# A ViT layer with a routed FFN on one core: two tiles' second LayerNorm placed before the last pair's softmax quotient, two output projections moved behind the first MLP block, and four matmuls that nobody reads

## The chip, the cores and the metric

The kernel runs on one core of one Trainium2 chip. The metric is the device time of one execution in microseconds (us); the time of a kernel is the median of several executions. Engines are named as in the profile: PE (TensorE, matmuls), PEld (its weight loads), DVE (VectorE), ACT (ScalarE), POOL (GpSimd), SP (the engine that issues most DMAs).

## The reference

Sixteen images of 3x96x96 are cut into 36 patches each, so there are 576 tokens of width 256. Everything is float32.

```python
h = patches(x) @ W_tok                                   # 576 x 768 @ 768 x 256
q, k, v = split(LN1(h) @ Wqkv + bqkv); q, k = rope(q), rope(k)
a = softmax(causal(q k^T / 4)) v                         # 16 heads of 16, 36 tokens per image
x2 = h + a @ Wo + bo
m = gelu(LN2(x2) @ W1 + b1) @ W2 + b2                    # 256 -> 1024 -> 256
h = LN(h + x2 + m)
e = argmax(h @ Wr + br); g = softmax(h @ Wr + br)[e]     # 8 experts, top 1
h = LN(h + g * (gelu(h @ W1[e] + b1[e]) @ W2[e] + b2[e]))
```

## The kernel before

The 576 tokens are five tiles `i` of 128 rows (the last has 64), `TILES`, `NT = 5`. The program is written by hand, one instruction stream per engine, with semaphores between them; the order inside a stream is the order of the code. The stages, one after the other, are: patch embedding, LN1 and QKV, attention, output projection and second LayerNorm, MLP, third LayerNorm and routing, and then eight expert blocks in rounds of four slots.

Attention goes over eight pairs of images (`PAIRS = 8`). A pair `p` holds 72 tokens. DVE subtracts the row maximum (`soft_in(p)`, lines 968 and 969), ACT takes the exponent (line 1218), PE transposes the probabilities (`turn_probs(p)`, line 620), ACT copies them (line 1225), PE multiplies by the values and by ones (`values(p)`, lines 636 and 641), and DVE divides: `soft_out(p)` is a reciprocal of the sums (line 976) and a multiply (line 977) that writes the pair's 72 columns of `oT` and counts `oT_ready` up. `oT` and `nT` are the same buffer.

`out_proj(i)` on PE (line 655) multiplies tile `i` of `oT` by `Wo` into PSUM bank `i`. It waits until all the pairs are divided that the tile needs: 2, 4, 6, 8 and 8 pairs for the tiles 0 to 4. One `pe.matmul` in float32 is two PE passes in the trace, so one `out_proj` is four.

`add_x2(i)` on DVE adds the residual (line 984), counts `x2_ready` up, and takes the tile's mean and variance (lines 888 and 889). `normalise(1, x2, lo, hi)` takes the inverse root of the variances of the tiles `lo` to `hi - 1` in nine small operations in a row (lines 342 to 352) and then writes each normalised tile (line 898), counting `nrm_ready[1]` up.

`transpose_tile(1, i)` on PE (line 504) transposes a normalised tile into bank 5 or 6 (`pay` in the rows is the buffer that the normalised tiles stand in); `affine_T(1, i)` on ACT (line 1186) applies gain and bias on the way to `nT` and counts `nT_ready[1]` up.

The MLP's first half goes over two parts of the tokens (`PARTS`: 0 to 255, 256 to 575) and in each over eight blocks of 128 hidden columns; block `q` (0 to 15) is written to bank `q % 4` (line 693) and goes through Gelu on ACT (line 1245). Part 0 needs the tiles 0 and 1 only. Blocks 0 to 3 wait until the bank has been read by `add_x2` (`x2_ready`), and the tiles 2, 3 and 4 are transposed in front of the blocks 4, 5 and 6. The second half of the MLP is line 712.

SP issues the loads of the first seven experts' weights (line 424, 2 MB each) as soon as the last `values` is done. `keep_busy(n)` issues `n` matmuls of 128x256 whose result nobody reads; the kernel before has it at three places of the routing (line 727).

Of the kernel before, what the change touches and what calls it, by code (L numbers as in the profile page):

```python
# [32 lines left out]
P = 128  # L33
# [4 lines left out]
NT = len(TILES)  # L38
# [4 lines left out]
PAIRS = IMGS // 2  # L43
# [83 lines left out]
def tower(nc, xT_d, tokw_d, wqkv_d, wo_d, w1_d, w2_d, we_d, wr_d, rows_d, cols_d, eb_d, const_d, out_d):  # L127
    ctx = ExitStack()
    with ctx:
        def sb(name, shape, dt=F32):  # L130
            return ctx.enter_context(nc.sbuf_tensor(name, shape, dt))

        def sem(name):
            return ctx.enter_context(nc.semaphore(name))

        lay, cw = const_layout()
        const = sb("const", [P, cw])

        def cst(name):
            return const[:, lay[name][0]:lay[name][1]]  # L140

        ident = cst("ident")
# [11 lines left out]
        def carve(n):  # L154
            at[0] += n
            assert at[0] <= (E - RES) * EXP_W
            return early[:, at[0] - n:at[0]]
# [24 lines left out]
        x2 = carve(NT * D).rearrange("p (i c) -> p i c", i=NT)  # L182
# [63 lines left out]
        bank = [score[b // 2][:, (b % 2) * 512:(b % 2 + 1) * 512] for b in range(4)]  # L246
# [40 lines left out]
        pT_ready = sem("pT_ready")  # L287
        av_mm = sem("av_mm")
        oT_ready = sem("oT_ready")
# [203 lines left out]

        @block.tensor
        def _(pe):
            def transpose_tile(l, i):

                t0, n = TILES[i]
                b = bank[(1 if l == 2 else 5) + i % 2]
                pe.wait_ge(nrm_ready[l], i + 1)  # L500
                if i >= 2:
                    pe.wait_ge(nT_ready[l], i - 1)
                for k in range(KT):
                    last = pe.transpose(b[:, k * P:k * P + n], nrm[l][0:n, i, k * P:(k + 1) * P], ident[0:n, 0:n])  # L504
                last.then_inc(nT_mm[l], 1)
# [51 lines left out]
            def turn_qk(i):  # L557
# [10 lines left out]
                last.then_inc(qkT_mm, 1)  # L568

            transpose_tile(0, 1)  # L570
            for i in range(NT):
                project_qk(i)
# [38 lines left out]
            def turn_probs(p):  # L611
                pe.wait_ge(prob_ready, p + 1)
                if p >= 1:
                    pe.wait_ge(pT_ready, p)
                else:
                    pe.wait_ge(nT_ready[0], NT)
                    pe.wait_ge(qT_ready, NT)
                    pe.wait_ge(km_ready, NT)
                for g in range(HP):
                    last = pe.transpose(bank45[0:HG * SEQ, g * P:(g + 1) * P],  # L620
                                        prob[:, p % 2, g * HG * SEQ:(g + 1) * HG * SEQ], ident)
                last.then_inc(pT_mm, 1)

            def values(p):
                b = bank[6 + p % 2]
                pe.wait_ge(pT_ready, p + 1)
                pe.wait_ge(vb_ready, p + 1)
                if p == 0:
                    pe.wait_ge(vt_ready, NT)
                if p >= 2:  # L630
                    pe.wait_ge(oT_ready, p - 1)
                same = cst("vmask")[0:HG * SEQ, 0:VW]
                for t in range(KT):
                    for im in range(2):
                        for g in range(4):
                            pe.matmul(b[g * VW:(g + 1) * VW, t * PW + im * SEQ:t * PW + (im + 1) * SEQ],
                                      vb[0:HG * SEQ, 2 * p + im, 4 * t + g, :],
                                      pT[0:HG * SEQ, p % 2, 4 * t + g, im * SEQ:(im + 1) * SEQ],
                                      start=True, stop=True)
                    for g in range(4):  # L640
                        last = pe.matmul(b[g * VW:(g + 1) * VW, (KT + t) * PW:(KT + t + 1) * PW], same,
                                         pT[0:HG * SEQ, p % 2, 4 * t + g, :], start=True, stop=True)
                last.then_inc(av_mm, 1)

            def out_proj(i):

                t0, n = TILES[i]
                if i == 0:
                    pe.wait_ge(mlp_in, 64)
                    pe.wait_ge(dif_ready, PAIRS)  # L650
                if i == 3:
                    pe.wait_ge(pT_ready, PAIRS)
                pe.wait_ge(oT_ready, -(-(t0 + n) // (2 * SEQ)))
                for k in range(KT):
                    last = pe.matmul(bank[i][0:n, 0:D], oT[:, k, t0:t0 + n], wo[:, k, :],
                                     start=(k == 0), stop=(k == KT - 1))
                last.then_inc(wo_mm, 1)
# [13 lines left out]
            values(PAIRS - 2)  # L671
            turn_probs(PAIRS - 1)
            out_proj(0)
            values(PAIRS - 1)
            for i in range(1, NT):
                out_proj(i)
            pe.wait_ge(oT_ready, PAIRS)
            transpose_tile(1, 0)
            transpose_tile(1, 1)

            for s, (h0, h1) in enumerate(PARTS):
                pe.wait_ge(nT_ready[1], -(-h1 // P))
                for j in range(FT):
                    q = s * FT + j

                    if q < 4:
                        pe.wait_ge(x2_ready, q + 1)
                    if FT - 1 - LATE <= q < FT - 1:
                        transpose_tile(1, NT - FT + 1 + q)
                    if q >= 4:  # L690
                        pe.wait_ge(hid_ready, q - 3)
                    for k in range(KT):
                        last = pe.matmul(bank[q % 4][:, 0:h1 - h0], w1[:, k, j * P:(j + 1) * P],  # L693
                                         nT[:, k, h0:h1], start=(k == 0), stop=(k == KT - 1))
                    last.then_inc(up_mm, 1)

            for i, (t0, n) in enumerate(TILES):
# [5 lines left out]
                if i == NT - 1:  # L703
# [4 lines left out]
                              start=True, stop=False, skip_group_check=True)  # L708
                for j in range(FT):
# [3 lines left out]
                                     start=(j < step), stop=(j >= FT - step))  # L713
# [3 lines left out]
            def logits(i):  # L717
# [3 lines left out]
                    last = pe.matmul(bank[3][0:n, i * LW:(i + 1) * LW], nT[:, k, t0:t0 + n], wr[:, k, :],  # L721
                                     start=False, stop=(k == KT - 1), skip_group_check=True)
                return last

            def keep_busy(n):
                for _ in range(n):
                    pe.matmul(bank[7][:, 0:2 * P], ident, const[:, 0:2 * P], start=True, stop=True)

            transpose_tile(2, 0)
            for i in range(1, NT):  # L730
# [9 lines left out]
            def up_bias(r, lo=0, hi=GP):  # L740
                for s in range(lo, hi):
                    if r:
                        pe.wait_ge(eh_ready[s], r)
                    for g in range(GP):
# [11 lines left out]
                      start=True, stop=False, skip_group_check=True)  # L756
            for j in range(NT):
# [3 lines left out]
                                 start=False, stop=(j == NT - 1), skip_group_check=True)  # L761
# [109 lines left out]
        def _(v):  # L871
# [13 lines left out]
            def stats(src, i):  # L885
                n = TILES[i][1]
                seen[0] += 1
                link(v.bn_stats(bst[0:n, i, :], src[0:n, i, :]))  # L888
                v.bn_aggr(mv[0:n, i, :], bst[0:n, i, :]).then_inc(stat_ready, 1)

            def normalise(l, src, lo, hi):

                v.wait_ge(stat_ready, seen[0])
                vh, y, a, b = (nw[:, j, lo:hi] for j in range(4))
                inverse_root(v, link, vh, y, a, b, mv[:, lo:hi, 1])
                for i in range(lo, hi):
                    n = TILES[i][1]
                    v.tensor_scalar(nrm[l][0:n, i, 0:D], src[0:n, i, :], mv[0:n, i, 0:1], nw[0:n, 1, i:i + 1],  # L898
                                    ALU.subtract, ALU.mult).then_inc(nrm_ready[l], 1)
# [41 lines left out]
            for lo, hi in ((0, 1), (1, 3), (3, NT)):  # L941
                for i in range(lo, hi):
                    if i == NT - 1:
                        n = TILES[i][1]
# [28 lines left out]
            def soft_out(p):  # L973
                v.wait_ge(av_mm, p + 1)
                b = bank[6 + p % 2]
                link(v.reciprocal(rinv[:, p % 2, :], b[:, KT * PW:2 * KT * PW]))  # L976
                v.tensor_tensor(oT[:, :, p * PW:(p + 1) * PW], b[:, 0:KT * PW].rearrange("p (t n) -> p t n", t=KT),
                                rinv[:, p % 2, :].rearrange("p (t n) -> p t n", t=KT), ALU.mult).then_inc(oT_ready, 1)

            def add_x2(i):  # L980
                n = TILES[i][1]
                v.wait_ge(wo_mm, i + 1)
                v.wait_ge(mid_ready, i + 1)
                v.tensor_tensor(x2[0:n, i, :], bank[i][0:n, 0:D], mid[0:n, i, :], ALU.add).then_inc(x2_ready, 1)
                v.wait_ge(x2_ready, i + 1)
                stats(x2, i)
# [3 lines left out]
            for p in range(1, PAIRS + 2):  # L990
                if p < PAIRS:
                    soft_in(p)
                if p == PAIRS + 1:
                    add_x2(0)
                if p >= 2:
                    soft_out(p - 2)
            add_x2(1)
            normalise(1, x2, 0, 2)
            for i in range(2, NT):
                add_x2(i)  # L1000
            normalise(1, x2, 2, NT)
# [9 lines left out]
            for lo, hi in ((0, 2), *((i, i + 1) for i in range(2, NT))):  # L1011
                for i in range(lo, hi):
                    n = TILES[i][1]
# [416 lines left out]
```

## Time and profile before

| | us |
|---|---|
| median of three executions | 178.16 |
| lowest and highest of the three | 176.96, 179.31 |
| the profiled execution, device time | 176.35 |
| its span, first to last instruction | 174.4 |
| PE busy / DVE busy in the span | 150.0 / 114.3 |

The span is what the trace shows; the device time of the same execution is 1.95 us more, before the first instruction and after the last. In the trace each row of the timeline has a start and a duration in us; a row with xN merges N instructions and its duration goes to the end of the last. Matmuls overlap: the next one starts before the one before it has ended, so a stream is counted from start to start.

### The profile page before, as it was taken

How to read it: one execution, taken by the hardware profiler on the slowest of the kernel's cores; microseconds unless marked ns; L12 is line 12 of the kernel's file. 1: busy time of each engine (PE TensorE's matmuls, PEld its weight loads, DVE VectorE, ACT ScalarE, POOL GpSimd, SP SyncE). 2: the span in 40 equal slices, each digit the busy share in tenths (PEclk: the TensorE clock that was granted, in tenths of full speed). 3: DMA queues.
4: the chain of work that ended last, by engine and by line, in shares of the span. 5: the costliest groups of instructions: out<-in, count | busy, mean ns of one | idle time of the engine just before them, and what ended most of it. 6: DMA issues, size and time to landing. Idle time of an engine off the chain costs nothing.

```text
span 174.4 us, 4750 instructions
## 1 busy us (share of the span) xinstructions
PE 150.0 (86%) x1918; PEld 103.2 (59%) x1918; DVE 114.3 (66%) x343; ACT 56.4 (32%) x127; POOL 55.7 (32%) x59
## 2 busy tenths in 40 slices
PE   0999999567888896899999998699999999999910
PEld 0878555245667673787788866475665555555800
DVE  0018899989599998897014886965919283645660
ACT  2002434347454511784410014566303040312000
POOL 1002059887099800089700000024340120202022
PEclk9999999999999999999999999999999999999996
DMA  5999803302600129999999990405999999997000
GB/s 158 324 404 421 340 30 91 103 4 43 144 4 6 30 59 406 425 428 428 436 428 428 425 381 15 134 6 162 394 315 413 418 423 417 417 417 300 9 25 17
DMA packets 9291, 42.85 MB, mean 246 GB/s; under 512 B 1478, under 2 KB 4553, under 8 KB 6194
## 3 DMA queue, kind: packets, MB, share of 16 engines
q1 hardware_dynamic: 8690, 41.13, 60.2%
q0 software_dynamic: 576, 1.38, 2.5%
q8 instruction: 17, 0.28, 0.7%
q14 instruction: 8, 0.07, 0.1%
HBM read 40.73 MB, written 1.97 MB: 245 GB/s over the span
## 4 chain that ended last, share of the span: by engine, by line
PE 58%; DVE 30%; issue 5%; ACT 2%; DMA 2%; POOL 1%; SPq 0%; POOLq 0%; DVEq 0%
PE bank L822 12%; PE bank L803 12%; PE bank L693 9%; PE bank L712 8%; PE bank L512 6%; DVE scr L928 4%; DVE rinv L976 3%; DVE expert_w L969 3%; DVE mx L968 3%; PE bank L779 2%; DVE bst L888 2%; DMA expert_w<-tokw_in 2%; PE bank L745 1%; PE bank L770 1%; DVE expert_w L937 1%
## 5 line engine op out<-in xcount | busy, mean ns | idle before, releaser
L822 PE MATMUL bank<-expert_w,scr 128*32 128x256 f32 x384 | 22.4, 379 | 0.0
L803 PE MATMUL bank<-expert_w,scr 128*32 128x256 f32 x352 | 20.1, 380 | 0.0
L1360 POOL DMA_INDIRECT scr<-token_rows,tidi x6 | 6.8, 1125 | 36.9 <-DVE tidi L1081 36.0
L1262 ACT ACTIVATE scr<-bank 128x256 f32<-128x256 f32 x24 | 9.0, 383 | 27.4 <-PE bank L803 25.7
L693 PE MATMUL bank<-nT,expert_w 128*128 128x256 f32 (+1 forms) x64 | 16.4, 409 | 1.3 <-ACT nT L1186 1.3
L512 PE MATMUL bank<-expert_w 128*128 128x256 f32 (+1 forms) x60 | 14.0, 417 | 4.0 <-DMA expert_w<-tokw_in 4.0
L822 PEld LDWEIGHTS bank<-expert_w,scr 128*32 128x32 f32 x384 | 12.9, 110 | 7.6 <-DMA expert_w<-we_in 0.4
L1376 POOL DMA_INDIRECT out<-res,eti x6 | 6.0, 992 | 35.7 <-DVE res L1148 35.7
L712 PE MATMUL bank<-w,scr 128*128 128x256 f32 (+1 forms) x80 | 15.9, 380 | 0.0
L803 PEld LDWEIGHTS bank<-expert_w,scr 128*32 128x32 f32 x352 | 10.6, 110 | 7.5 <-ACT scr L1266 0.2
L512 PEld LDWEIGHTS bank<-expert_w 128*128 128x128 f32 (+1 forms) x60 | 10.7, 198 | 6.6 <-DMA expert_w<-tokw_in 4.0
L693 PEld LDWEIGHTS bank<-nT,expert_w 128*128 128x128 f32 x64 | 11.8, 190 | 4.7 <-ACT nT L1186 1.6
L712 PEld LDWEIGHTS bank<-w,scr 128*128 128x128 f32 (+1 forms) x80 | 13.2, 179 | 2.2
L1137 DVE SCALAR_TENSOR_TENSOR res<-bank,scr 128x256 f32<-128x256 f32 x6 | 2.9, 483 | 17.2 <-PE bank L822 17.2
L1186 ACT ACTIVATE nT<-bank,cols 128x128 f32<-128x128 f32 (+1 forms) x20 | 7.7, 444 | 12.9 <-PE bank L504 12.9
L1338 POOL TENSOR_TENSOR expert_w<-expert_w,const 72x512 f32<-72x512 f32 x8 | 10.0, 1274 | 5.7 <-DMA expert_w<-v_scratch 5.7
L620 PE MATMUL bank<-const,expert_w 128*72 128x128 f32 x64 | 8.5, 276 | 3.0 <-ACT expert_w L1218 2.2
L1323 POOL TENSOR_TENSOR scr<-scr,const 128x512 f32<-128x512 f32 (+1 forms) x5 | 7.7, 1537 | 9.5 <-DVE scr L908 9.4
L1245 ACT ACTIVATE scr<-bank,cols 128x256 f32<-128x256 f32 (+1 forms) x16 | 8.0, 501 | 6.2 <-PE bank L693 6.2
L1354 POOL TENSOR_TENSOR res<-res,expert_w 128x256 f32<-128x256 f32 (+1 forms) x5 | 5.3, 1060 | 14.2 <-DVE pay L898 14.2
L1016 DVE TENSOR_TENSOR mid<-bank,res 128x256 f32<-128x256 f32 (+1 forms) x5 | 2.1, 420 | 11.7 <-PE bank L712 11.7
L888 DVE BATCH_NORM_STATS2 bst<-res 128x6 f32<-128x256 f32 (+1 forms) x5 | 2.1, 423 | 11.3 <-ACT res L1177 11.3
(165 smaller groups left out, 286.1 us busy)
## 6 DMA issues: line engine op xcount, KB each, us to landing
expert_w<-we_in SPq DMA_DIRECT2D x8, 2048.0 KB, 19.8
expert_w<-we_in SPq DMA_DIRECT2D x14, 1024.0 KB, 11.3
expert_w<-xT_in SPq DMA_DIRECT2D x6, 288.0 KB, 4.0
expert_w<-w_in SPq DMA_DIRECT2D x1, 1024.0 KB, 10.4
w<-w_in SPq DMA_DIRECT2D x1, 1024.0 KB, 12.0
expert_w<-tokw_in SPq DMA_DIRECT2D x6, 128.0 KB, 4.3
expert_w<-wqkv_in SPq DMA_DIRECT2D x1, 768.0 KB, 8.5
const<-consts_in SPq DMA_DIRECT2D x1, 765.0 KB, 6.0
```

The lines of the kernel that those rows point to most:

```text
L512: last = pe.matmul(bank[i][at:at + n, 0:D], xT[:, k, t0:t0 + n], tokw[:, k, :], start=(k < step), stop=(k >= PATCH_K - step))
L620: last = pe.transpose(bank45[0:HG * SEQ, g * P:(g + 1) * P], prob[:, p % 2, g * HG * SEQ:(g + 1) * HG * SEQ], ident)
L693: last = pe.matmul(bank[q % 4][:, 0:h1 - h0], w1[:, k, j * P:(j + 1) * P], nT[:, k, h0:h1], start=(k == 0), stop=(k == KT - 1))
L712: last = pe.matmul(bank[(4 + i) % 8][at:at + n, 0:D], hidT[:, j, t0:t0 + n], w2[:, j, :], start=(j < step), stop=(j >= FT - step))
L803: last = pe.matmul(bank[s][g * SL:(g + 1) * SL, 0:FG], xeT[:, r % 2, k, s * SL:(s + 1) * SL], w1_of(e, g, k) if r < RF else spare_w1_of(e, ...
L822: last = pe.matmul(y[s * SL:(s + 1) * SL, 0:D], ehT[:, r % 2, s, j * SL:(j + 1) * SL], w2_of(place(r, s), j) if r < RF else spare_w2_of(pl ...
L928: last = v.tensor_tensor(s4[:, :, a, :], q4[:, :, 1 - a, :], sn[:, :, a, :].broadcast_to((n, 2 * H, HD // 2)), ALU.mult)
L1186: last = a.activation(nT[:, k, t0:t0 + n], bank[5 + i % 2][:, k * P:k * P + n], ACT.Identity, scale=cols[:, g * KT + k:g * KT + k + 1], bi ...
L1245: a.activation(hidT[:, j, h0:h1], bank[q % 4][:, 0:h1 - h0], ACT.Gelu, bias=cols[:, 4 * KT + j:4 * KT + j + 1]).then_inc(hid_ready, 1)
L1262: a.activation(eh[:, s, :], bank[s][:, 0:FG], ACT.Gelu).then_inc(eh_ready[s], 1)
L1323: g.tensor_tensor(ropec[0:n, i % 2, :].rearrange("p (h c) -> p h c", c=HD), qk[0:n, i % 2, :].rearrange("p (h c) -> p h c", c=HD), cs, ALU ...
L1338: g.tensor_tensor(vb[0:R, 2 * p:2 * p + 2, :, :].rearrange("p i g c -> p i (g c)"), vrep[0:R, 2 * p:2 * p + 2, :], vm, ALU.mult)\
```

## The change

On PE, `out_proj(1)` goes in front of the last `values`, `out_proj(2)` stays behind it, and `out_proj(3)` and `out_proj(4)` go behind block 0 of the MLP. Three matmuls without a reader go in front of the transposes of the tiles 0 and 1 (into bank 5, so the stream waits for `pT_ready` as well), and one behind them (into bank 4). The wait for all eight pairs in front of the transposes becomes one for seven. On DVE, `add_x2(1)` and `normalise(1, x2, 0, 2)` go in front of `soft_out(7)`. No other instruction is added or removed; `keep_busy` gets a bank as its argument and is defined further up.

```diff
+            def keep_busy(n, b=7):
+                for _ in range(n):
+                    pe.matmul(bank[b][:, 0:2 * P], ident, const[:, 0:2 * P], start=True, stop=True)
...
             out_proj(0)
+            out_proj(1)
             values(PAIRS - 1)
-            for i in range(1, NT):
-                out_proj(i)
-            pe.wait_ge(oT_ready, PAIRS)
+            out_proj(2)
+            pe.wait_ge(oT_ready, PAIRS - 1)
+            pe.wait_ge(pT_ready, PAIRS)
+            keep_busy(3, 5)
             transpose_tile(1, 0)
             transpose_tile(1, 1)
+            keep_busy(1, 4)
 
             for s, (h0, h1) in enumerate(PARTS):
                 pe.wait_ge(nT_ready[1], -(-h1 // P))
                 for j in range(FT):
                     q = s * FT + j
 
+                    if q == 1:
+                        out_proj(NT - 2)
+                        out_proj(NT - 1)
                     if q < 4:
                         pe.wait_ge(x2_ready, q + 1)
...
                 if p == PAIRS + 1:
                     add_x2(0)
+                    add_x2(1)
+                    normalise(1, x2, 0, 2)
                 if p >= 2:
                     soft_out(p - 2)
-            add_x2(1)
-            normalise(1, x2, 0, 2)
             for i in range(2, NT):
                 add_x2(i)
             normalise(1, x2, 2, NT)
```

How PE's stream stands from the first output projection to the first transposed tile of the MLP. The kernel before (655 is `out_proj`, 636 and 641 are `values(7)`, 504 a transposed tile, 693 an MLP block; bank01 is the banks 0 and 1 together):

```order
L655 MATMUL bank01<-wo,nT 128x256 x2
L636 MATMUL bank67<-scr,expert_w 32x36 x8
L641 MATMUL bank67<-scr,const 32x72 x4
L636 MATMUL bank67<-scr,expert_w 32x36 x8
L641 MATMUL bank67<-scr,const 32x72 x4
L655 MATMUL bank01<-wo,nT 128x256 x2
L655 MATMUL bank23<-wo,nT 128x256 x4
L655 MATMUL bank45<-wo,nT 64x256 x2
L504 MATMUL bank45<-const,pay 128x128 x2
L504 MATMUL bank67<-const,pay 128x128 x2
L693 MATMUL bank01<-nT,expert_w 128x256 x4
L693 MATMUL bank23<-nT,expert_w 128x256 x4
```

The changed kernel from the end of `values(7)` on, where the same lines are numbered 645 (`values`), 659 (`out_proj`), 508 (transposes) and 703 (MLP), and 498 is the matmul without a reader:

```order
L645 MATMUL bank67<-scr,const 32x72 x4
L659 MATMUL bank23<-wo,nT 128x256 x2
L498 MATMUL bank45<-const 128x256 x3
L508 MATMUL bank45<-const,pay 128x128 x2
L508 MATMUL bank67<-const,pay 128x128 x2
L498 MATMUL bank45<-const 128x256
L703 MATMUL bank01<-nT,expert_w 128x256 x2
L659 MATMUL bank23<-wo,nT 128x256 x2
L659 MATMUL bank45<-wo,nT 64x256 x2
L703 MATMUL bank01<-nT,expert_w 128x256 x2
L703 MATMUL bank23<-nT,expert_w 128x256 x4
L508 MATMUL bank45<-const,pay 128x128 x2
```

The projections of the tiles 3 and 4 have moved from ahead of the first transposes to between the MLP's blocks 0 and 1.

How DVE's stream stands at the same place. The kernel before (984, 888 and 889 are `add_x2`; 976 and 977 are `soft_out(7)`; 345 is the first operation of the inverse root):

```order
L984 TENSOR_TENSOR expert_w<-bank01,mid 128x256
L888 BN_STATS bst<-expert_w 128x6
L889 BN_AGGR mv<-bst 128x2
L976 RECIPROCAL rinv<-bank67 128x144
L977 TENSOR_TENSOR nT<-bank67,rinv 128x2x72
L984 TENSOR_TENSOR expert_w<-bank01,mid 128x256
L888 BN_STATS bst<-expert_w 128x6
L889 BN_AGGR mv<-bst 128x2
L345 TENSOR_SCALAR nw<-mv 128x2
```

The changed kernel, from the end of the same root on (904 writes a normalised tile, 982 and 983 are `soft_out(7)`, 990, 894 and 895 are `add_x2` of the tiles 2 and 3):

```order
L352 SCALAR_TENSOR_TENSOR nw<-nw 128x2
L904 TENSOR_SCALAR pay<-expert_w,mv,nw 128x256 x2
L982 RECIPROCAL rinv<-bank67 128x144
L983 TENSOR_TENSOR nT<-bank67,rinv 128x2x72
L990 TENSOR_TENSOR expert_w<-bank23,mid 128x256
L894 BN_STATS bst<-expert_w 128x6
L895 BN_AGGR mv<-bst 128x2
L990 TENSOR_TENSOR expert_w<-bank23,mid 128x256
```

The quotient of the last pair has moved behind the two normalised tiles; the tiles 2 to 4 follow it as before.

## Rows read from the trace of the kernel before

**Rows 1.** The page: the chain that ended last, by engine and by line
```profile
PE 58%; DVE 30%; issue 5%; ACT 2%; DMA 2%; POOL 1%; SPq 0%; POOLq 0%; DVEq 0%
```

**Rows 2.** Stretches: engines' busy time, then granted PE clock, DMA share, GB/s
```profile
core 0: us, PE busy (x) PEld busy (x) DVE busy (x) ACT busy (x) POOL busy (x), PEclk, DMA share, GB/s
66.00:68.00 2.00, 1.44 (x7) 0.49 (x5) 1.65 (x10) 0.00 (x0) 0.00 (x0) 1.00 0.96 401
68.00:70.00 2.00, 0.67 (x4) 0.40 (x4) 1.93 (x6) 0.99 (x3) 0.00 (x0) 1.00 0.96 410
90.00:100.00 10.00, 10.00 (x48) 8.81 (x47) 6.14 (x26) 0.00 (x0) 0.00 (x0) 1.00 1.01 431
105.00:106.00 1.00, 1.00 (x11) 0.93 (x9) 0.86 (x5) 0.67 (x2) 0.00 (x0) 1.00 0.04 16
171.00:172.00 1.00, 0.00 (x0) 0.00 (x0) 0.00 (x0) 0.00 (x0) 0.36 (x1) 0.50 0.05 20
```

**Rows 3.** Timeline of PE: start, duration, what, idle time before and its releaser
```profile
60.83 1.07 PE L620 MATMUL bank<-const,expert_w 128*72 128x128 f32 x8 [0.24 <-ACT expert_w L1218]
61.73 1.03 PE L655 MATMUL bank<-wo,nT 128*128 128x256 f32 x4
62.69 0.34 PE L636 MATMUL bank<-scr,expert_w 72*32 72x36 f32 x16
63.34 4.10 PE L655 MATMUL bank<-wo,nT 128*128 128x256 f32 x16
68.56 0.67 PE L504 MATMUL bank<-const,pay 128*128 128x128 f32 x4 [1.12 <-DVE pay L898]
70.57 3.72 PE L693 MATMUL bank<-nT,expert_w 128*128 128x256 f32 x16 [1.33 <-ACT nT L1186]
74.12 0.38 PE L504 MATMUL bank<-const,pay 128*128 128x128 f32 x2
76.65 10.61 PE L693 MATMUL bank<-nT,expert_w 128*128 128x256 f32 x40
```

**Rows 4.** Timeline of PE in narrow stretches: single passes
```profile
62.38 0.38 PE L655 MATMUL bank<-wo,nT 128*128 128x256 f32 x1
70.89 0.38 PE L693 MATMUL bank<-nT,expert_w 128*128 128x256 f32 x1
73.91 0.38 PE L693 MATMUL bank<-nT,expert_w 128*128 128x256 f32 x1
```

**Rows 5.** Timeline of DVE
```profile
62.80 0.42 DVE L984 TENSOR_TENSOR expert_w<-bank,mid 128x256 f32<-128x256 f32 x1
63.82 1.03 DVE L976 RECIPROCAL rinv<-bank 128x144 f32<-128x144 f32 x1
64.88 0.31 DVE L977 TENSOR_TENSOR nT<-bank,rinv 128x144 f32<-128x144 f32 x1
65.10 0.41 DVE L984 TENSOR_TENSOR expert_w<-bank,mid 128x256 f32<-128x256 f32 x1
66.23 0.17 DVE L345 TENSOR_SCALAR nw<-mv 128x2 f32<-128x2 f32 x1
68.00 0.74 DVE L898 TENSOR_SCALAR pay<-expert_w,mv,nw 128x256 f32<-128x256 f32 x2
69.67 0.41 DVE L984 TENSOR_TENSOR expert_w<-bank,mid 128x256 f32<-128x256 f32 x1
70.67 0.40 DVE L984 TENSOR_TENSOR expert_w<-bank,mid 64x256 f32<-64x256 f32 x1
71.76 0.17 DVE L345 TENSOR_SCALAR nw<-mv 128x3 f32<-128x3 f32 x1
73.55 1.05 DVE L898 TENSOR_SCALAR pay<-expert_w,mv,nw 128x256 f32<-128x256 f32 x3
```

**Rows 6.** Timeline of ACT
```profile
69.01 1.50 ACT L1186 ACTIVATE nT<-bank,cols 128x128 f32<-128x128 f32 x4 [6.43 <-PE bank L504]
70.53 1.28 ACT L1245 ACT_TABLE_LOAD   x1
```

**Rows 7.** The chain that ended last: the first expert block
```profile
116.90 3.51 PE bank L803 x64
```

More of the change, by code:

```diff
@@ L723, in logits @@
                 return last
-            def keep_busy(n):
-                for _ in range(n):
-                    pe.matmul(bank[7][:, 0:2 * P], ident, const[:, 0:2 * P], start=True, stop=True)
             transpose_tile(2, 0)
```

## The prediction

> **What bounds the kernel now.** I began with the chain that ended last: PE holds 58% of it and DVE 30% [rows 1], so the question is at each place which of the two is late. Around the change I then read the stretches. In 66 to 70 us PE is busy for 1.44 and 0.67 us out of two times 2.00, while DVE has 1.65 and 1.93 [rows 2]: here DVE is late, and PE waits. From 90 to 100 us PE is busy all of the time [rows 2], and the timeline shows its MLP blocks without a gap from 70.57 us on [rows 3]. So whatever moves the start of PE's stream in the MLP, or holds it up inside, moves the end. The timeline of PE names two waits: 1.12 us for the first normalised tile, and 1.33 us, after the transposes, for ACT's two tiles of `nT` [rows 3]. Those 2.45 us, 1.4% of the time, are all that this place has to give. The granted clock is 1.00 throughout it [rows 2].
>
> **Part 1: DVE's new order.** Between `add_x2(0)` and `add_x2(1)` stands the quotient of pair 7: `add_x2(1)` starts at 65.10 us, the quotient at 63.82 [rows 5]. Without it, `add_x2(1)` can start at 63.82, if its projection is done. That was moved too: `out_proj(0)` starts at 61.73, its fourth and last pass at 62.38, so a pass takes (62.38 - 61.73) / 3 = 0.217 us [rows 3, 4], and DVE starts on the result 0.42 us after the last pass starts (62.80, rows 5). `out_proj(1)` right behind it has its last pass at 61.73 + 7 x 0.217 = 63.25, and DVE could start at 63.67: in time. So everything down to the transposes goes 1.28 us earlier: the normalised tiles from 68.00 to 66.72 [rows 5], the transposes from 68.56 to 67.28, ACT's tiles from 69.01 to 67.73 [rows 6], block 0 of the MLP from 70.57 to 69.29 [rows 3]. Gain so far 1.28 us.
>
> **Part 2: what PE does in front of that.** After `out_proj(1)` (ends its stream at 63.47) come `values(7)`, 63.34 - 62.69 = 0.65 us [rows 3], `out_proj(2)`, 4 x 0.217 = 0.87, and three unread matmuls, six passes or 1.30 us: to 66.3, ahead of the transposes at 67.28. The fourth unread matmul, 0.43 us, starts when the four transposes are through (67.28 + 0.67 = 67.95, rows 3) and is over by 68.4, ahead of 69.29. So the four cost nothing: PE's own waits hide them. Without that cover they would cost at most 8 x 0.217 = 1.74 us; less than nothing only by way of the clock (a rival below). The added wait on `pT_ready` is for ACT's last copy, which `values(7)` waited for already: nothing. `values(7)` ends 0.87 us later, since `out_proj(1)` stands before it; that holds back `soft_out(7)`, which DVE now reaches later still (67.38), and the loads of the expert weights. These load until shortly before 105 us (DMA share 0.04 there, rows 2) and are first read at 116.90 [rows 7]: some 11 us of cover, cost nothing.
>
> **Part 3: the two projections inside the MLP.** They are no longer in PE's waiting time but in its full stream: 8 passes x 0.217 = 1.74 us. Block 0, from 69.29, takes 0.32 for its first pass (70.57 to 70.89, rows 3, 4) and 3 x 0.217 for the others: to 70.26. `out_proj(3)` needs the last quotient, which DVE has by 67.38 + (64.88 - 63.82) + 0.31 = 68.75 [rows 5]: no wait. The two run to 72.00, and the blocks 1 to 3 to 72.00 + 12 x 0.217 = 74.61. Before, PE was there at 74.12 [rows 3], its last pass having started at 73.91 [rows 4]. So by PE's stream alone the change loses 1.74 - 1.28 = 0.46, with rounding 0.49 us.
>
> **Part 4: the wait that comes new.** In front of block 4 stands the transpose of tile 2, and tile 2 is normalised together with the tiles 3 and 4. Before, the third row of L984 in question, `add_x2(4)`, started at 70.67, the root at 71.76, the normalised tiles at 73.55 [rows 5]; the first of the three was there some 0.42 later (the two tiles of 68.00 to 68.74 and the transposes at 68.56 give the lag: 0.56 us from the start of L898 to the transpose, rows 3, 5), so tile 2 could go at 74.11, and PE came at 74.12: no slack at all. Now `out_proj(3)` has its last pass at 70.26 + 3 x 0.217 = 70.91, DVE takes it up 0.42 later, at 71.33, instead of at 69.67. From there the durations are as before: `add_x2(4)` 1.00 later, 72.33 (`out_proj(4)`, last pass 71.78, allows 72.20); the root 1.09 later, 73.42; the tiles 1.79 later, 75.21; the transpose 0.56 later, 75.77. PE has been ready since 74.61 and waits 1.16 us. Behind the waiting transpose stands all of PE's stream, and for that all the rest waits.
>
> A rule of the Trainium skill bears on this step. Row first: PE stood idle for 0.24 us until 60.83, for the probabilities of pair 7, and `out_proj(0)`, whose pairs had long been divided, came only behind them, at 61.73 [rows 3]. "TensorE: Matmul & The Clock Gate", section "Step-by-step: what each phase is for", says that weight loads may be pulled ahead but matmuls stay in program order; the trace agrees. Were it otherwise, `out_proj(3)` could run at 68.8 in the wait before block 0, and DVE would not be late.
>
> **The sum.** Tile 2's transpose goes from 74.12 to 75.77: +1.65 us, made of -1.28 (earlier start), +1.74 (projections in the stream), +0.03 rounding and +1.16 (new wait). Behind it PE is without a gap (40 passes of blocks in 10.61 us from 76.65, rows 3), so nothing takes it back: POOL's and SP's work on the same tiles only shifts with it. The profiled execution took 176.35 us, and would take 178.0. The median of the runs shown is 178.16, 1.81 above it, and the three lie between 176.96 and 179.31; I add the difference to the median: 178.16 + 1.65 = 179.8 us, 0.9% more. The new wait is the uncertain term: at its least it is nothing (DVE in time, sum +0.49), at its most PE stands still for the whole shift of DVE, 71.33 - 69.67 = 1.66. I take 1.16, from the rows. A measurement of this kernel can tell about 2%, 3.56 us, from no change; this is inside.
>
> **Rivals.**
> *DVE is not late* (tile 2 is ready when PE comes): +0.49, 178.65 us. For it speaks that the lag of 0.42 from matmul to DVE is one instance; against it that 1.16 us would have to be found in a chain whose every link has a duration here.
>
> *The early start is kept* (faster): PE's two projections fall into time that it would have waited in anyway behind block 0, for instance for the Gelu, whose table load ends at 71.81 [rows 6]. Then the start decides: 178.16 - 1.28 = 176.9. It needs at least 1.74 us of idle PE in blocks 1 to 7; the rows show none, so this decides only if the matmul record misses a gap.
>
> *The clock.* The median lies 1.81 us above the profiled run. If that were a lower granted clock after PE's thin stretch from 67.4 to 70.6, which the profiled run did not have, the unread matmuls would prevent it: 178.16 - 1.81 + 1.65 = 178.0. For it: after the last matmul the granted clock does fall, to 0.50, and it reads so at 171 us [rows 2]. Against it: in the thin stretch it read 1.00. The same page of the Trainium skill, section "What's actually happening", says that the half clock is the resting state and activity lifts it, with which the row at 171 us agrees; of the thin stretch it settles nothing.
>
> *The clock falls in the changed kernel* (slower by over 2%): the new wait of 1.16 us comes soon after a stretch with only 0.67 + 0.43 us of work in some 3 us. Half clock doubles a pass to 0.43; it would take 1.9 / 0.217, some nine passes at half clock, to pass the 2%, and the sixteen passes of blocks 4 to 7 would give 178.16 + 1.65 + 3.5 = 183.3. Against it: before, the same place was emptier and kept 1.00.
>
> **How the numbers follow.** Forecast 0.62; DVE not late 0.12; the clock of before cured 0.14; early start kept 0.07; clock lost 0.05. The forecast's own range is 179.8 with the spread of the three runs, 1.2 each way: 178.6 to 181.0. Down to 177.2 it takes in the two cases at 178 and 178.65 with most of their spread; up to 181.3 a longer wait. Faster by over 2% (below 174.6) no mechanism gives: 0.02. Slower by over 2% (above 181.7): the lost clock and the forecast's upper tail, 0.07. Within: 0.91.
>
> **What would show it.** In the changed profile: `soft_out(7)` behind the two normalised tiles; block 0 of the MLP 1.28 us earlier, at about 69.3; eight passes of the projections at 70.3 to 72.0; then PE idle for about 1.2 us in front of tile 2's transpose at 75.8, released by DVE's normalised tile; MLP and all behind it some 1.6 us later. I am wrong if PE does not wait there, if block 0 starts no earlier, or if the granted clock differs from 1.00 between 66 and 100 us.

## The result, and the profile after

The changed kernel took 179.72 us (median of 21 executions, 178.20 to 184.17) against 177.22 us for the kernel before (21 executions beside them, 175.84 to 181.10). The ratio is 1.0121 with a 95% interval of 1.0097 to 1.0145: 2.1 us slower (1.7 to 2.6), inside the 2% that count as no change. Predicted were 179.8 us, 1.65 us more than before. The ratio leaves out executions over 1.5% longer than the fastest of their kernel (six of the changed kernel's 21, in five of which the mean granted clock was 0.965 to 0.969); the profiled one is one of these five, so its span (180.1 us) is longer than that of a typical execution, and its times are read here only up to the MLP, where its clock is 1.00 (2.4 GHz). The medians of all the executions differ by 2.50 us.

In the timeline of PE of the changed kernel, the lines 659, 508, 703 and 498 are the projections, the transposes, the MLP blocks and the unread matmuls (start, duration, what, idle time before and its releaser):

```profile
61.96 1.89 PE L659 MATMUL bank<-wo,nT 128*128 128x256 f32 x8
64.43 1.13 PE L659 MATMUL bank<-wo,nT 128*128 128x256 f32 x4
65.40 1.46 PE L498 MATMUL bank<-const 128*128 128x256 f32 x6
67.41 0.77 PE L508 MATMUL bank<-const,pay 128*128 128x128 f32 x4 [0.55 <-DVE pay L904]
68.01 0.60 PE L498 MATMUL bank<-const 128*128 128x256 f32 x2
69.44 1.13 PE L703 MATMUL bank<-nT,expert_w 128*128 128x256 f32 x4 [0.84 <-ACT nT L1192]
70.41 2.03 PE L659 MATMUL bank<-wo,nT 128*128 128x256 f32 x8
72.37 2.86 PE L703 MATMUL bank<-nT,expert_w 128*128 128x256 f32 x12
75.85 0.44 PE L508 MATMUL bank<-const,pay 128*128 128x128 f32 x2 [0.62 <-DVE pay L904]
76.13 1.03 PE L703 MATMUL bank<-nT,expert_w 128*128 128x256 f32 x4
```

This execution has its first projection 0.23 us later than that of before (61.73, rows 3), so times are compared from there. The two waits of before, 1.12 and 1.33 us [rows 3], are now 0.55 and 0.84; without the unread matmuls, which fill the rest, they are 1.94 and 1.34 (e2). Block 0 comes after 69.44 - 61.96 = 7.48 us instead of 8.84. And there is a third wait, of 0.62 us, in front of tile 2's transpose, released by DVE's line 904: the new one. The same place on DVE (990 is a tile's sum, 904 the normalised tiles, 1022 the first sum of the third LayerNorm, which reads the MLP's first finished tile):

```profile
64.05 0.40 DVE L990 TENSOR_TENSOR expert_w<-bank,mid 128x256 f32<-128x256 f32 x1
66.94 0.74 DVE L904 TENSOR_SCALAR pay<-expert_w,mv,nw 128x256 f32<-128x256 f32 x2
67.59 1.05 DVE L982 RECIPROCAL rinv<-bank 128x144 f32<-128x144 f32 x1
71.47 0.42 DVE L990 TENSOR_TENSOR expert_w<-bank,mid 128x256 f32<-128x256 f32 x1 [1.48 <-PE bank L659]
72.50 0.40 DVE L990 TENSOR_TENSOR expert_w<-bank,mid 64x256 f32<-64x256 f32 x1
75.39 1.05 DVE L904 TENSOR_SCALAR pay<-expert_w,mv,nw 128x256 f32<-128x256 f32 x3
92.53 0.42 DVE L1022 TENSOR_TENSOR mid<-bank,res 128x256 f32<-128x256 f32 x1 [8.95 <-PE bank L722]
```

DVE, which had no idle time here before [rows 5], now waits 1.48 us for tile 3's projection. That projection stands behind block 0 on PE, and the DVE work behind it is what PE waits for next. The first sum of the third LayerNorm stands at 92.53 - 61.96 = 30.57 us from the first projection; before, it stood at 90.75 - 61.73 = 29.02:

```profile
90.75 0.42 DVE L1016 TENSOR_TENSOR mid<-bank,res 128x256 f32<-128x256 f32 x1 [9.01 <-PE bank L712]
```

So up to the end of the MLP the change loses 1.55 us. I call this span, from the first projection to the first sum of the third LayerNorm, the stage; it was the same to 0.01 us in all profiles of one order of this place whose clock held (before 29.02 and 29.03, changed 30.57, 30.57 and 30.58), which makes it a sharper measure than the time.

### The profile page after: what moved, and what is told of

The parts are those of the page before. It is cut to its first block, busy times and chain, and to the rows that moved or that the text cites. A ratio compares the mean times of both kernels' runs of the same rounds, so it can differ in the third digit from the quotient of the medians.

```text
span 180.1 us, 4766 instructions
## 1 busy us (share of the span) xinstructions
PE 154.9 (86%) x1926; PEld 106.1 (59%) x1926; DVE 114.3 (63%) x343; ACT 56.8 (32%) x127; POOL 55.4 (31%) x59
## 4 chain that ended last, share of the span: by engine, by line
PE 56%; DVE 30%; issue 5%; DMA 4%; ACT 2%; POOL 1%; SPq 0%; POOLq 0%; DVEq 0%
PE bank L809 13%; PE bank L828 10%; PE bank L722 8%; PE bank L703 7%; PE bank L516 6%; DVE scr L934 4%; DVE expert_w L975 3%; DVE mx L974 3%; DVE rinv L982 3%; PE bank L785 2%; DMA out<-res,eti 2%; DVE bst L894 2%; DMA expert_w<-tokw_in 2%; PE bank L659 2%; PE bank L751 1%
## 5 line engine op out<-in xcount | busy, mean ns | idle before, releaser
L828 PE MATMUL bank<-expert_w,scr 128*32 128x256 f32 x384 | 22.1, 379 | 0.0
L809 PE MATMUL bank<-expert_w,scr 128*32 128x256 f32 x352 | 21.9, 404 | 0.0
L828 PEld LDWEIGHTS bank<-expert_w,scr 128*32 128x32 f32 x384 | 12.9, 110 | 7.3
L809 PEld LDWEIGHTS bank<-expert_w,scr 128*32 128x32 f32 x352 | 11.1, 117 | 8.9 <-issue 2.1
L982 DVE RECIPROCAL rinv<-bank 128x144 f32<-128x144 f32 x8 | 8.4, 1049 | 1.8 <-PE bank L645 1.8
```

What stands on the lines that cost most here:

```text
L809: last = pe.matmul(bank[s][g * SL:(g + 1) * SL, 0:FG], xeT[:, r % 2, k, s * SL:(s + 1) * SL], w1_of(e, g, k) if r < RF else spare_w1_of(e, ...
L828: last = pe.matmul(y[s * SL:(s + 1) * SL, 0:D], ehT[:, r % 2, s, j * SL:(j + 1) * SL], w2_of(place(r, s), j) if r < RF else spare_w2_of(pl ...
```

## The experiments

Ratios are to the kernel before, run beside it on the same chip; from e1 to e11 its median was 177.05 to 177.55 us.

**e1, the changed kernel again**, without an edit.

> The changed kernel as it is, for a second profile. Theory (start 1.28 us earlier, projections 1.74 us in PE's stream, about 0.8 to 1.2 us of new wait for tile 2): the end of the MLP 1.5 us later than before, and with a granted clock of 1.00 in the routing stretch (108 to 125 us) the whole span 1.5 to 1.7 us longer. Rival (something behind the MLP also loses): the span is over 2.1 us longer while the MLP's end is 1.5 us later, at a granted clock of 1.00.

Measured: ratio 1.0118 (1.0066 to 1.0171). In its profile the clock is 1.00 to the end of the expert rounds, and the stage is 93.58 - 63.01 = 30.57 us again:

```profile
63.01 1.89 PE L659 MATMUL bank<-wo,nT 128*128 128x256 f32 x8
93.58 0.42 DVE L1022 TENSOR_TENSOR mid<-bank,res 128x256 f32<-128x256 f32 x1 [8.94 <-PE bank L722]
```

Its span is 177.3 us, 2.9 over that of before, where 1.5 to 1.7 was expected: 1.55 in the stage, 1.28 ahead of it (63.01 against 61.73), and hardly anything behind. What stands ahead of the stage is the same program in both. Against the second profile of before (e8, span 174.6 us) it is 2.7 us: 1.54 in the stage, 0.39 ahead of it, and 0.77 behind (83.72 against 82.95 us from the first sum of the third LayerNorm to the end). So single spans do not settle whether something behind the MLP also loses; the stage does not depend on them.

**e8, the kernel before again**, without an edit.

> The kernel before as it is, for a second profile. Theory: from the first output projection to the MLP's end it takes the same as in the first profile (29.0 us from the first pass of out_proj to the first sum of the third LayerNorm), and what differs between executions lies ahead of the attention (first output projection at 61.7 to 63.3 us in the profiles of the changed kernels) and in the last stores. Rival (the changed kernels lose something ahead of the change): the first output projection again at 61.7 us or earlier.

Measured: ratio 1.0022 (0.9979 to 1.0065). The first projection came at 62.62 us, and the stage was 91.65 - 62.62 = 29.03:

```profile
62.62 1.03 PE L655 MATMUL bank<-wo,nT 128*128 128x256 f32 x4
91.65 0.42 DVE L1016 TENSOR_TENSOR mid<-bank,res 128x256 f32<-128x256 f32 x1 [8.99 <-PE bank L712]
```

So the way to the first projection differs from execution to execution for before too. In all profiles here it came between 61.64 and 63.25 us, in no order with the edits. The profile on which the prediction was made had an early one, and the three runs shown with it lay high (the medians of all later sets are 177.05 to 177.55). So the 1.81 us between them need no fallen clock. The early start is not all of it: e8's profiled execution, with a start 0.89 us later, took 176.52 us against 176.35.

**e3, tile 2 normalised alone.** The changed kernel, with DVE's end of the stage so:

```diff
-            for i in range(2, NT):
-                add_x2(i)
-            normalise(1, x2, 2, NT)
+            add_x2(2)
+            normalise(1, x2, 2, 3)
+            for i in range(3, NT):
+                add_x2(i)
+            normalise(1, x2, 3, NT)
```

> The changed kernel, but tile 2 is normalised by itself right after its own add_x2, the tiles 3 and 4 together afterwards. Theory (the new wait is DVE's late tile 2): PE finds tile 2 ready in front of block 4, the wait of about 0.8 us goes, and tile 3 comes just about in time for block 5; 0.6 to 0.9 us faster than the changed kernel, so 0.7 to 1.3 us over before. Rival (PE's stream alone decides, the wait is not on the path): same as the changed kernel within 0.2 us.

Measured: ratio 1.0108 (1.0070 to 1.0145), stage 91.98 - 62.16 = 29.82 us, 0.80 over before and 0.75 under the changed kernel. The transpose of tile 2 now comes without a wait, and only tile 3's has a hair of delay:

```profile
70.62 2.03 PE L659 MATMUL bank<-wo,nT 128*128 128x256 f32 x8
72.58 2.86 PE L703 MATMUL bank<-nT,expert_w 128*128 128x256 f32 x12
75.28 0.38 PE L508 MATMUL bank<-const,pay 128*128 128x128 f32 x2
75.49 1.03 PE L703 MATMUL bank<-nT,expert_w 128*128 128x256 f32 x4
76.38 0.44 PE L508 MATMUL bank<-const,pay 128*128 128x128 f32 x2
```

By the stage, the new wait was on the path and cost 0.75 us. The time does not show this: e3 lies only 0.2 us under e1 (0.0010 x 177.05), where 0.6 to 0.9 was expected, and with intervals of 0.7 and 0.9 us each way it neither shows nor excludes 0.75. What is left in the stage is the projections in the stream (72.58 - 70.62 = 1.96 us) less the earlier start (1.36), 0.60, and some 0.2 behind.

**e4, the projections in front of block 0.**

```diff
             keep_busy(1, 4)
+            out_proj(NT - 2)
+            out_proj(NT - 1)
...
-                    if q == 1:
-                        out_proj(NT - 2)
-                        out_proj(NT - 1)
```

> The changed kernel, but the projections of the tiles 3 and 4 stand in front of block 0 (behind the fourth unread matmul) instead of behind it. Theory: they start at about 69.2 us, block 0 at about 71.1 (1.6 us later than in the changed kernel), DVE has tile 3's sum 1.2 us earlier, and PE comes to tile 2 without a wait: 1.0 to 1.3 us faster than the changed kernel, 0.2 to 0.6 us over before. Rival (the earlier start of block 0 is what counts): 1.0 us or more slower than the changed kernel.

Measured: ratio 1.0044 (1.0013 to 1.0075), stage 92.64 - 63.25 = 29.39 us, 0.37 over before, 1.18 under the changed kernel.

```profile
69.30 0.60 PE L498 MATMUL bank<-const 128*128 128x256 f32 x2
70.42 2.11 PE L659 MATMUL bank<-wo,nT 128*128 128x256 f32 x8 [0.52 <-DVE nT L982]
72.46 3.72 PE L702 MATMUL bank<-nT,expert_w 128*128 128x256 f32 x16
76.01 0.38 PE L508 MATMUL bank<-const,pay 128*128 128x128 f32 x2
```

Block 0 starts 1.73 us later than in the changed kernel (9.21 against 7.48 from the first projection), and the end of the MLP is earlier all the same. So an early block 0 is no gain by itself, with the projections still to come behind it. Against before, where the projections stand in front of block 0 too, block 0 is 0.37 us later (9.21 against 8.84), and that is all that e4 loses in the stage.

**e5, DVE's new order alone.** The kernel before with `add_x2(1)` and `normalise(1, x2, 0, 2)` in front of `soft_out(7)`; PE as before.

> The kernel before with DVE's new order alone; PE's stream is that of before, without unread matmuls. Theory: tile 1's sum is taken up at 64.4 us (its projection stands behind the last values), the two tiles are normalised by 68.1, but the transposes stand behind the projections of the tiles 3 and 4, which now wait for the late quotient (69.35): block 0 at about 73.6 instead of 70.57, 3.0 us over before at a granted clock of 1.00, and 4 to 6 us over it if the clock falls, since PE has nothing to do from 65.1 to 69.5. Rival (normalising earlier is a gain by itself): at most 1.3 us faster than before.

Measured: ratio 1.0329 (1.0276 to 1.0382). The stage is 98.19 - 62.27 = 35.92 us, 6.9 over before.

```profile
70.16 3.94 PE L655 MATMUL bank<-wo,nT 128*128 128x256 f32 x8 [4.28 <-DVE nT L977]
74.03 1.12 PE L504 MATMUL bank<-const,pay 128*128 128x128 f32 x4
76.32 5.41 PE L693 MATMUL bank<-nT,expert_w 128*128 128x256 f32 x16 [1.17 <-ACT nT L1186]
```

The projections wait for the late quotient, the transposes for the projections, and after 4.28 us of waiting the eight passes take 3.94 us instead of 2.03: the clock has fallen. The stretches of this run (engines' busy time, then the granted clock in the third column from the end):

```profile
66.00:70.00 4.00, 0.00 (x0) 0.00 (x0) 3.62 (x15) 0.00 (x0) 0.00 (x0) 0.94 0.95 393
70.00:74.00 4.00, 3.84 (x8) 1.93 (x8) 1.98 (x7) 0.00 (x0) 0.00 (x0) 0.50 1.03 442
74.00:78.00 4.00, 2.83 (x9) 2.13 (x9) 3.45 (x15) 2.79 (x5) 0.00 (x0) 0.50 0.98 418
```

The range expected for a fallen clock, 4 to 6 us, holds the timed 5.8; this profile's own loss is higher.

**e6, PE's new order with DVE's order of before.**

> PE's new order and its four unread matmuls, with DVE's order of before (the quotient in front of tile 1's sum). Theory: block 0 starts 0.4 us later than before, since the quotient waits for the last values that come 0.45 us later; the projections (1.74 to 1.96 us) are in PE's stream, and tile 3's sum 1.0 us behind its projection makes PE wait some 0.8 us for tile 2: 3.2 to 3.5 us over before. Against the changed kernel that is 1.7 to 1.9 us, the worth of DVE's new order once PE's is there. Rival (the projections' place does not matter): 0 to 0.5 us over before.

Measured in the profile, with the clock at 1.00 in the stage: 94.42 - 62.00 = 32.42 us, 3.40 over before, 1.85 over the changed kernel. So DVE's new order is worth 1.85 us once PE's new order is there; the rival is out. The timed ratio is higher, 1.0274 (1.0225 to 1.0323): the profiled execution was the fastest of the six, with a mean clock of 0.989, and the others had 0.978 to 0.980, one 0.949. Where their clock fell the runs don't show; the wait in front of the transposes is the longest of the profiles with unread matmuls:

```profile
69.30 0.76 PE L508 MATMUL bank<-const,pay 128*128 128x128 f32 x4 [2.40 <-DVE pay L904]
77.74 0.44 PE L508 MATMUL bank<-const,pay 128*128 128x128 f32 x2 [0.62 <-DVE pay L904]
```

**e2, without the unread matmuls.**

```diff
-            keep_busy(3, 5)
             transpose_tile(1, 0)
             transpose_tile(1, 1)
-            keep_busy(1, 4)
```

> The changed kernel without its four unread matmuls. Theory: they lie wholly in PE's waits, so the time is that of the changed kernel within 0.3 us (about 1.6 to 2.1 us over before), block 0 starts at the same place. Rival (they take up PE): 0.4 to 1.7 us faster than the changed kernel. Rival (they keep the clock up): the granted clock falls under 1.00 between 66 and 80 us, and passes of 0.43 us instead of 0.22 make it 1 to 3.5 us slower than the changed kernel.

Measured: ratio 1.0206 (1.0167 to 1.0246), 1.6 us over the changed kernel by the difference of its ratio to that of e1 (0.0088 x 177.05); stage 94.43 - 62.22 = 32.21, 1.64 over it. The theory's "same" is wrong and the rival on the clock right. In the other five executions the mean clock was 0.973 to 0.982 (0.971 in the profiled one); where it fell in those is not shown. PE's timeline and the stretches:

```profile
67.76 0.67 PE L508 MATMUL bank<-const,pay 128*128 128x128 f32 x4 [1.94 <-DVE pay L902]
69.77 2.07 PE L701 MATMUL bank<-nT,expert_w 128*128 128x256 f32 x4 [1.34 <-ACT nT L1190]
71.63 2.71 PE L659 MATMUL bank<-wo,nT 128*128 128x256 f32 x8
```

```profile
66.00:68.00 2.00, 0.24 (x2) 0.22 (x3) 1.77 (x9) 0.00 (x0) 0.00 (x0) 1.00 0.65 229
68.00:70.00 2.00, 0.66 (x5) 0.42 (x4) 1.93 (x4) 1.77 (x5) 0.00 (x0) 0.89 1.04 442
70.00:72.00 2.00, 2.00 (x5) 1.61 (x6) 0.21 (x2) 1.14 (x2) 0.00 (x0) 0.50 0.98 418
72.00:74.00 2.00, 2.00 (x8) 1.14 (x6) 0.60 (x2) 0.35 (x1) 0.00 (x0) 0.76 1.01 434
```

PE's start of block 0 has hardly moved (7.55 us after the first projection, against 7.48), but its four passes take 2.07 us instead of 1.13. So the four unread matmuls take nothing from PE's time, and hold its clock.

**e7, unread matmuls alone.** The kernel before with two in front of the transposes of the tiles 0 and 1 and one behind them.

> The kernel before with three unread matmuls and nothing else: two in front of the transposes of the tiles 0 and 1, one behind them. Theory: they lie in PE's waits and before's clock does not fall here, so no difference (0.3 us either way). Rival (the clock of before falls in this stretch in some executions, and the unread matmuls prevent it): 0.5 to 1.8 us faster than before.

Measured: ratio 1.0012 (0.9976 to 1.0047), stage 90.61 - 61.64 = 28.97. No difference: before, the two late projections fill this stretch, and there is no clock to save.

**e9, three more unread matmuls in the changed kernel**: one more in front of the transposes, one more in front of block 0, one in front of tile 2's transpose.

> The changed kernel with three more unread matmuls in what is left of PE's waits: one more in front of the first transposes, one more in front of block 0, and one in front of tile 2's transpose. Theory (the clock of the changed kernel holds here as it is; its loss is 1.55 us of stream and wait): the same as the changed kernel, 1.6 to 2.1 us over before. Rival (in some executions the changed kernel's clock falls in this stretch, which would be the 0.6 us that the timed runs have over the trace's 1.55): 0.4 us or more faster than the changed kernel, at most 1.6 us over before.

Measured: ratio 1.0115 (1.0071 to 1.0159), stage 93.14 - 62.56 = 30.58. As the changed kernel; its remaining waits cost no clock in the stage. Two of the twelve executions had a mean clock of 0.968 and 0.969, so the falls that the changed kernel has in some executions were still there.

**e10, five instead of three unread matmuls behind the ranks in the routing** of the changed kernel (`keep_busy(3)` becomes `keep_busy(5)`).

> The changed kernel with five instead of three unread matmuls behind the ranks in the routing stretch, where the first profile of the changed kernel had its clock at 0.50. Theory (that fall belongs to single executions and has nothing to do with the change): the undisturbed executions are as those of the changed kernel, 1.6 to 2.1 us over before, and none has the mean clock of 0.965 to 0.969 of the disturbed ones (6 of 27 so far). Rival (the fall is what the change costs): within 0.5 us of before.

Measured: ratio 1.0096 (1.0060 to 1.0133), stage 92.76 - 62.18 = 30.58. No execution of the twelve had a mean clock under 0.98. The loss of the change stays. The theory's other half, that the falls have nothing to do with the change, does not hold: the counts in the last section, e11's with them, are against it.

**e11, a plain shift.** The kernel before with unread matmuls in PE's full stream:

```diff
+                    if q == 8:
+                        for c in (2 * P, 2 * P, 2 * P, P):
+                            pe.matmul(bank[7][:, 0:c], ident, const[:, 0:c], start=True, stop=True)
```

> The kernel before with a plain delay of the changed kernel's size: seven eighths of the two projections' work as unread matmuls (six passes of 256 columns and two of 128) in PE's full stream in front of MLP block 8, 6 x 0.217 + 2 x 0.11 = 1.52 us. Theory (PE's stream in the MLP is the path, what is put into it comes out at the end): the MLP's end 1.5 us later, the undisturbed executions 1.5 us over before, as the changed kernel by its trace, and if the place of the routing stretch alone decides how often the clock falls in it, executions with a mean clock of 0.965 to 0.969 again, one to four of twelve. Rival (the delay is partly taken back behind the MLP): under 1.0 us. Rival (the falls need the changed order): none with such a clock.

Measured: ratio 1.0100 (1.0058 to 1.0143), 1.8 us; stage 93.13 - 62.59 = 30.54, 1.52 over before, as worked out beforehand:

```profile
79.35 1.68 PE L688 MATMUL bank<-const 128*128 128x256 f32 x8
93.13 0.43 DVE L1019 TENSOR_TENSOR mid<-bank,res 128x256 f32<-128x256 f32 x1 [10.52 <-PE bank L715]
```

What is put into PE's stream in the MLP comes out at the end, whole. And four of the twelve executions had a mean clock of 0.957 to 0.968 (of the 17 of before beside them none was under 0.979), so such falls need no changed order; the shift is enough. Where they lie in e11 is not shown: its profile is of an execution without one.

## Why the prediction was right, point by point

**What bounds.** PE's stream in the MLP does: e11 shows a delay of 1.52 us there unchanged at the third LayerNorm.

**Part 1, the earlier start (-1.28).** Tile 1's sum came 1.28 us earlier (64.05 - 61.96 = 2.09 us after the first projection, against 3.37), the tiles 1.29, block 0 1.36: the transposes started 0.47 us after line 904 did, not 0.56.

**Part 2, the unread matmuls (0).** They lie in PE's waits, as the timeline shows. But "cost nothing" missed what they are for: without them the changed kernel loses 1.64 us more by the clock (e2). The prediction asked only whether they cure a fall of the kernel before, and e7 shows that before had nothing to lose there; it is the change itself that empties the stretch, and fills it again.

**Part 3, the projections in the stream (+1.74).** They take 72.37 - 70.41 = 1.96 us from the first pass to the next block, and the next block's first pass takes 0.32 instead of 0.217: together 0.3 us more than worked out. The step of 0.217 us holds from tile 0 to tile 1 in the changed kernel (eight passes in 1.89 us); the extra stands at tile 4, the one of 64 rows: 0.31 us into it (71.06 to 71.37), 0.27 for its first pass, 0.31 out of it. Before, the step into it was the same (66.05 to 66.36), inside the 16 passes of 4.10 us [rows 3].

**Part 4, the new wait (+1.16).** This was the most oversized term. From pass to pass it is 75.85 - (72.37 + 2.86 - 0.38 + 0.217) = 0.78 us: PE came 0.2 us later than worked out, by the extra of part 3 less the earlier block 0, and the transpose followed line 904 by 0.46 instead of 0.56. PE's idle time in it is 0.62 us, where about 1.2 was to be seen. e3 takes the wait away and gets 0.75 in the stage.

**The sum.** -1.36 + 1.96 + 0.10 + 0.78 is 1.48; in the trace the transpose of tile 2 stands 1.50 us later (13.89 against 12.39 from the first projection) and the MLP's end 1.55; predicted 1.65. Two terms were off by 0.3 and 0.4 us in opposite ways, and for the most part that is no accident: as long as PE waits for tile 2, any delay of PE ahead of that place only shortens the wait, and the sum follows DVE's chain. That chain was forecast to 0.05 us: line 904 starts 75.39 - 61.96 = 13.43 us after the first projection, and 75.21 - 61.73 = 13.48 was worked out. The rest is the lag from there to the transpose, 0.46 instead of 0.56.

That 179.8 us was forecast and 179.72 measured is luck, though. The median of before came out at 177.22 instead of 178.16, 0.94 lower, and the medians differ by 2.50 instead of 1.65, 0.85 more; the two nearly cancel.

**The rivals.** "DVE is not late" is out by the wait in the changed profile and by e3; "the early start is kept" by the stage, 1.55 us longer, and by e4, which starts block 0 later than the changed kernel and ends the MLP earlier. "The clock of before cured" is out by e7. "The clock falls in the changed kernel" was right that it can, but in the one execution where the place is shown it fell in the routing, and at the new wait the clock was 1.00.

**What stays open.** The timed ratio says 1.7 to 2.6 us, the trace 1.55. e1, e9, e10 and e11 have intervals that hold 1.5 to 1.55 us, but their middles lie at 1.7 to 2.1. No row of the profiles shows a place for the rest in the order of the work. From the first sum of the third LayerNorm to the first expert result all profiles whose clock held agree to 0.03 us. Behind it two places vary. From the first expert result to the last the profiles took 37.62 to 38.67 us, in no order with the edits (before 38.32, e8 37.62, e1 38.41). The last store is the other candidate: it came 4.00 us after the last sum in both profiles of before and between 4.00 and 5.32 in those of the edited kernels, e7 (5.25) included, where the store ahead of it landed 4.0 us after its issue instead of 2.3 as before. Whether the shift makes that more frequent was not tried.

No order tried here beats the kernel before. Of the 5.9 us of DVE work between the first sum and the two normalised tiles, the quotient is 1.28, and PE's two projections need it; put late, they land in PE's full stream (the changed kernel, e3) or hold up block 0 (e4), put early, they fill a wait that PE has anyway.

## What to carry to other kernels

Work that stands in an engine's wait is free there; moving it out to end the wait earlier pays only if the wait shrinks by more than the work is long. Here a 1.96 us piece of PE work left its wait to bring the next stage forward by 1.36 us. Follow each moved instruction to its reader, too: tile 2 had next to no slack in the kernel before, and a projection that moved behind one MLP block came back as a wait of PE itself.

## What the runs showed of the hardware

The clock hung on little. In e2 PE was busy for 0.24 and 0.66 us of two times 2 us, and its clock was at 0.50 (1.2 GHz) in the stretch after; with eight passes more in that place (the changed kernel) it stayed at 1.00:

```profile
66.00:68.00 2.00, 1.45 (x8) 0.87 (x8) 1.82 (x8) 0.12 (x1) 0.00 (x0) 1.00 0.80 295
68.00:70.00 2.00, 1.16 (x7) 0.71 (x6) 1.89 (x5) 1.98 (x5) 0.00 (x0) 1.00 0.98 410
70.00:72.00 2.00, 2.00 (x10) 1.40 (x9) 0.49 (x2) 1.17 (x2) 0.00 (x0) 1.00 1.03 434
```

More surprising: with a shift alone, a fall of the clock is more frequent. A mean clock of 0.969 or less was seen in 1 of 88 executions of the kernel before (those run beside e1 to e11, with e8's), in 6 of 27 of the changed kernel, in 2 of 12 of e9, in 4 of 12 of e11, the plain shift, and in none of 12 with two more unread matmuls in the routing (e10). That these two prevent it is not shown: at the 8 of 39 of the changed kernel and e9, twelve executions without one would come about once in 16 such sets by chance. The profile of the changed kernel shows such a fall, in the routing and the first expert block:

```profile
112.00:116.00 4.00, 2.99 (x21) 2.31 (x21) 3.76 (x21) 1.05 (x2) 0.00 (x0) 1.00 0.45 149
116.00:118.00 2.00, 2.00 (x14) 1.85 (x15) 1.00 (x5) 1.76 (x1) 0.08 (x1) 0.68 0.00 0
118.00:120.00 2.00, 2.00 (x18) 1.48 (x21) 0.30 (x2) 0.60 (x3) 1.10 (x1) 0.50 0.12 23
120.00:122.00 2.00, 2.00 (x24) 0.83 (x20) 1.90 (x6) 1.98 (x3) 1.29 (x1) 0.50 0.12 43
```

It costs 3.29 us there: from the routing's first maximum to the first expert result it is 25.33 us in that execution and 22.04 in e1. The stretch ahead of it has the same instructions in the kernel before and the changed one, only 1.55 us later. Why a later place is worse was not settled.
